# Loading the two large attention tables last, in ten chained pieces

### What does this kernel compute?

```python
def reference(x, ...):                       # x: 8 x 64 x 24 x 24
    x = _L0_conv_ref(x, ...)                 # deformable 3x3: offsets by a conv, bilinear samples, mask, einsum, norm, relu
    x = _L1_conv_ref(x, ...)                 # the same with a residual
    x = _L2_conv_ref(x, ...)                 # two 3x3 convs under a hard mask, residual
    return _L3_conv_ref(x, ...)

def cross_attention(x, wq, bq, wk, bk, wv, bv, gamma):
    q, k, v = conv1x1(x, wq, bq), conv1x1(x, wk, bk), conv1x1(x, wv, bv)
    e_h = jnp.where(diag, -jnp.inf, jnp.einsum('bchw,bckw->bhwk', q, k))
    e_w = jnp.einsum('bchw,bchv->bhwv', q, k)
    att = jax.nn.softmax(jnp.concatenate([e_h, e_w], axis=3), axis=3)
    ...
    return gamma * (out_h + out_w) + x

def _L3_conv_ref(x, ...):
    ctx_channel = cross(spatial_weighted(x, ...))
    ctx_spatial = cross(channel_weighted(x, ...))
    return cross(ctx_spatial + ctx_channel)
```

### What does the change do?

`pick` and `pick1` are taken out of the late arrays. SyncE issues them last of all loads, in pieces of 384 columns over 128 partitions (98 KB), six for `pick` and four for `pick1`, on a semaphore of their own; each piece is issued when the one ahead of it has landed. TensorE waits for all ten just before the first matmul that reads a table, in each attention pass.

```diff
 NEXT = ("woff1", "wdcn1", "xrel1")
+TABLES = ("pick", "pick1")
+PIECE = 384
+TABLE_PIECES = 2 * NG * (2 * GP + 2 * C) // PIECE
...
-        late = [n for n in const if n not in FIRST + SECOND + NEXT + ("wdcn0",)]
+        late = [n for n in const if n not in FIRST + SECOND + NEXT + TABLES + ("wdcn0",)]
...
             sp.dma_start(ublk[0:C, 0:C], a["wqr"]).then_inc(sem("late_loaded"), 16)
+            table_pieces = 0
+            for n in TABLES:
+                table = const[n][:].rearrange("p d g n -> p (d g n)")
+                source = a[n].rearrange("p d g n -> p (d g n)")
+                for first in range(0, table.shape[1], PIECE):
+                    if table_pieces:
+                        sp.wait_ge(sem("tables_loaded"), 16 * table_pieces)
+                    sp.dma_start(table[:, first:first + PIECE], source[:, first:first + PIECE]).then_inc(sem("tables_loaded"), 16)
+                    table_pieces += 1
             sp.wait_ge(sem("att_output"), 1)
...
                 w("lse_split", 2 * x + 2)
+                w("tables_loaded", 16 * TABLE_PIECES)
                 less_sums(x, 0)
```

### What did one profiled run look like?

The page is one execution under the profiler, slowest core; times in us unless marked ns, Lnnn a source line. Parts: engine busy times, 40 slices in busy tenths (PEclk is TensorE's granted clock), DMA queues, the critical chain, the costliest instruction groups (busy, mean ns, idle before and its releaser), DMA issues.

```text
span 136.5 us, 4694 instructions; the slowest of 8 cores (124.9 to 136.5 us)
## 1 busy us (share of the span) xinstructions
PE 111.7 (82%) x2057; PEld 82.8 (61%) x2057; DVE 70.0 (51%) x210; ACT 60.2 (44%) x132; POOL 8.3 (6%) x20
## 2 busy tenths in 40 slices
PE   6937999699999599999989939628999896997700
PEld 2623586467668575777778414518989785785600
DVE  0079826453340838865638870645047638456520
ACT  3064739565440609487714010239924481433600
POOL 8000300000000003000000000000050000030000
PEclk9995599955555559999999995995599999999995
DMA  2994259000000000000000000000000000000001
GB/s 53 233 264 83 28 89 277 4 5 5 2 5 0 0 5 5 0 5 5 5 5 2 5 0 0 0 0 0 0 0 5 0 5 0 5 0 5 5 20 33
DMA packets 4447, 3.96 MB, mean 29 GB/s; under 512 B 2403, under 2 KB 3654, under 8 KB 4424
## 3 DMA queue, kind: packets, MB, share of 16 engines
q1 hardware_dynamic: 4136, 3.52, 10.7%
q10 hardware_dynamic: 288, 0.10, 0.3%
HBM read 3.47 MB, written 0.15 MB: 27 GB/s over the span
## 4 chain that ended last, share of the span: by engine, by line
PE 59%; DVE 21%; issue 5%; DMA 4%; ACT 4%; DVEq 0%; ACTq 0%
PE psum L967 14%; PE psum L901 14%; PE psum L917 6%; DMA params_sb<-params 4%; PE psum L952 4%; PE psum L978 4%; PE psum L1114 3%; PE psum L928 3%; PE psum L1132 1%; PE psum L1166 1%; DVE es L809 1%; DVE st L807 1%; PE psum L1255 1%; PE psum L1223 1%; PE psum L1094 1%
## 5 line engine op out<-in xcount | busy, mean ns | idle before, releaser
L901 PE MATMUL psum<-zero 128*128 128x128 f16 x421 | 33.5, 237 | 0.0
L901 PEld LDWEIGHTS psum<-zero 128*128 128x128 f16 x421 | 27.6, 107 | 6.2 <-issue 2.7
L967 PE MATMUL psum<-prod,zt 30*64 30x42 f32 (+16 forms) x720 | 20.8, 264 | 1.5 <-issue 1.5
L967 PEld LDWEIGHTS psum<-prod,zt 30*64 30x64 f32 x720 | 18.0, 166 | 4.3 <-issue 3.2
L572 DVE TENSOR_SCALAR vy<-ay 128x240 f32<-128x240 f32 (+1 forms) x18 | 4.9, 273 | 15.6 <-ACT ay L408 15.5
L408 ACT ACTIVATE ay<-psum 128x240 f32<-128x240 f32 (+1 forms) x18 | 6.3, 348 | 12.3 <-PE psum L928 12.2
L978 PE MATMUL psum<-wdcn_sb,xq 64*30 64x288 f32 x160 | 8.0, 554 | 3.3 <-DVE xq L566 3.3
L603 DVE TENSOR_TENSOR prod<-vm,ax 128x450 f32<-128x450 f32 (+1 forms) x18 | 9.6, 535 | 2.1 <-PE psum L967 1.1
L917 PE MATMUL psum<-img,w_sb 128*64 128x288 f32 x48 | 8.0, 492 | 2.3 <-DVE img L748 2.3
L417 ACT ACTIVATE ax<-ax 128x450 f32<-128x450 f32 (+1 forms) x18 | 9.2, 508 | 0.6
L414 ACT ACTIVATE ax<-psum 128x450 f32<-128x450 f32 (+1 forms) x18 | 8.5, 474 | 0.6
(11 more groups left out here) (196 smaller groups left out, 156.6 us busy)
## 6 DMA issues: line engine op xcount, KB each, us to landing
wdcn_sb<-wdcn SPq DMA_DIRECT2D x2, 288.0 KB, 5.8
pick_sb<-pick SPq DMA_DIRECT2D x1, 576.0 KB, 6.0
w_sb<-w SPq DMA_DIRECT2D x2, 192.0 KB, 5.1
pick_sb<-pick SPq DMA_DIRECT2D x1, 384.0 KB, 6.2
img<-ximg SPq DMA_DIRECT2D x1, 340.0 KB, 4.8
selp_sb<-selp SPq DMA_DIRECT2D x1, 288.0 KB
out<-result SPq DMA_DIRECT2D x1, 144.0 KB
wk_sb<-wk SPq DMA_DIRECT2D x1, 128.0 KB, 2.5
```

What stands on the lines that cost most here:

```text
L901: last = mm(tile[:, SPARE:512], zero16[:, 0:128], zero16[:, SPARE:512], start=False, stop=True, skip_group_check=True)
L967: last = mm(at(sums[s], (r0 - sums_start(l, s)) * W + ca, [(W, r1 - r0), (1, cb - ca)]), zt[own, cx, k], at(prod[k % 2][own, :], (r0 - fir ...
```

### How fast was the old version?

| | us |
|---|---|
| median of three runs | 138.3 (137.69 to 138.54) |
| the profiled execution | 138.52 |
| its span on the slowest core (5) | 136.5 |
| TensorE busy in the span | 111.7 (82%) |
| VectorE busy | 70.0 (51%) |
| ScalarE busy | 60.2 (44%) |

### Faster or slower?

Change in run time: -4.9%.

The kernel takes 131.5 us (median of 4 runs, 130.32 to 132.96) against 138.42 us before (median of 4, 137.69 to 138.72): a ratio of 0.9507, 95% interval 0.9413 to 0.9601. That is 5% faster, inside the forecast range of 128.0 to 134.5 us and 1.1 us above the forecast.

What follows compares the result with a forecast made beforehand. The slowest core was taken to set the time: core 6's span of 128.6 us plus 2.0 us by which the profiled run exceeded its slowest span gives 130.6, less some tenths for middle cores: 130.4 us, range 128.0 to 134.5.

Steps and rivals of the forecast that it cites:

- That the time lies in the slow cores, not in the work: Slow cores 2 and 5: core 5 should come to run like core 6, 136.5 - 128.6 = 7.9 us less.
- That a hole without a semaphore was a late instruction fetch: Core 5 at 25.1 us: TensorE's 1.15 us idle time was its instruction fetch standing behind the bulk loads.
- That the hole, not the burst, takes the clock down: Core 5 after the start-up loads: the 1.15 us hole sent the granted clock to 0.5 for over 20 us.
- That the length of the burst is what counts: Start-up loads: without the tables, about 3.3 us at 300 GB/s, core 5's burst ends near 21 us, hole small or gone.
- That the new wait is free: TensorE's wait for the tables: ten pieces complete near 50 us, first reader at 107.7 us, so no cost.
- the term for the slowest of the other cores: Slowest span once cores 2 and 5 are mended: 128.6 us, taken from core 6 before the change.
- the relief that the prediction expected for the middle cores: Middle cores: the remaining loads may help them by some tenths of a us.

### Why was the prediction right?

**The main cause.** While the two whole tables were being loaded, a 16 KB packet of the instruction queue, by all signs TensorE's next instructions, came 1.5 to 5.9 us late (core by core, the kernel before against the one after). On two cores TensorE ran dry for about 1.2 us, and there the granted clock then fell to its lower level for over 20 us, which cost some 8 us. The slowest core sets the time, so one such core out of eight is enough. The number that shows it: with an idle time of 1.1 us put by hand into the changed kernel, with hardly any load in flight, three of the eight cores fell to a clock of 0.50 right behind it and spanned 134.6 to 135.7 us, the other five 126.5 to 127.9 us; with 0.4 us none fell (one execution each). And with the tables cut into ten pieces alone, in their old place and without any wait, the kernel took 129.62 us (128.61 to 132.52) beside 136.52 us (131.74 to 140.72) for the kernel before on the same chip.

**That the time lies in the slow cores, not in the work.** Right. The forecast was that the slowest core would come to run like a middle one, 136.5 - 128.6 = 7.9 us less. Core 5 went to 125.4 us and core 2 to 125.9 us, and TensorE's busy time on the slowest core fell from 111.7 to 103.3 us with the same 2057 matmuls.

**That a hole without a semaphore was a late instruction fetch.** Right, as far as traces can show it. The hole stood in front of the same matmul on five cores, and each went on 1.3 to 1.5 us after a 16 KB packet of the instruction queue had landed, at 21.5 us on one core and at 24.8 us on another. With the change that packet lands at 18.9 us on the core that was slowest, and the hole is gone. With whole tables issued last, a core stood still 256 instructions further on, again 1.5 us behind such a packet.

**That the hole, not the burst, takes the clock down.** Right, but not each time. The prediction had it that the hole sent the clock down; the hole made by hand, about as long, did so on three cores of eight in the traced execution. In a second one, not traced, seven of eight cores spanned over 132 us. In the kernel before, the slowest core spanned over 132 us in 15 of the 16 executions measured beside the experiments. How many cores fall, and how early, differs from one execution to the next, so the size of the gain is in part luck: there the kernel before took 136.17 us (median of 9) and 136.52 us (median of 7), not 138.42.

**That the length of the burst is what counts.** Half right, and the one step of the mechanism that needs mending. The prediction said that the tables were 3.3 us of the burst and that without them it would end near 21 us. On core 5 it was over by 20 us (DMA share 0.20 from 19 to 20 us). But with ten pieces issued at once behind the other loads the DMA engines were 0.8 busy up to 26 us, no core had a hole in this part, and the time was 132.06 us. What counts is whether the loads in flight are whole tables or pieces. With whole tables of 576 and 384 KB the packet landed so late that the fixed matmul ran 1.2 to 1.6 us behind it, on five of the eight cores after a wait. With pieces of 98 KB issued in the same place the packet landed 1.8 to 2.8 us ahead of that matmul, with pieces issued last and one at a time 2.6 to 3.5 us, and no core waited. The Trainium skill, in "DMA: Bandwidth & Descriptors", section "Queues, rings and completion order", says that each DMA engine takes turns between queues and drains a whole packet of some descriptors from one before it switches. Whether a whole table makes longer turns of this kind than a piece, no run here shows.

**That the new wait is free.** Right. Ten landings were put at 2.5 us each, in all by 50 us; the pieces followed each other every 2.28 us ((41.2 - 20.7) / 9) and were in by 43 us, 57 us ahead of their reader. But the wait between pieces was not needed either: without it the kernel took 132.06 us with the pieces at the end of the list and 129.62 us with them in the old place.

**The size.** 130.4 us was forecast and 131.5 us measured. Of the missing 1.1 us, 0.7 us is the term for the slowest of the other cores: it was taken as 128.6 us, from core 6, and is now 129.3 us on core 1, whose clock is 0.83, 0.83, 0.80 and 0.86 in the four stretches of 10 us from 60 to 100 us, where core 0 has 1.00, 0.83, 1.00 and 1.00. Another 0.2 us is the relief that the prediction expected for the middle cores, and the last 0.2 us is the median above the profiled execution (131.32 us). The bulk loads are over by 43 us, so these falls don't come from them. The first of them, at 62 us, stands 2 us behind a shorter hole without a semaphore (0.38 us at 60 us), which seven of the eight cores have before and after the change. In four runs the slowest core spanned 128.3 to 131.0 us.

**What stays open.** Why the same hole of 1.1 us takes the clock down on three cores and not on five. Why it then stays down for 24 us: on the other cores TensorE waits for 2.24 us, for ScalarE, at 34 to 40 us, and the clock falls for less than 4 us or not at all. And what it is in a whole table that delays the instruction packet: the amount put in the queues at once or the length of a row (4.6 and 3.1 KB against 768 bytes in a piece). By estimate 0.7 MB of pieces were in flight together (each landed 3.0 us after its issue, one was issued each 0.43 us) and did little harm, which speaks against the mere amount in flight. Only these two tables and one size of piece were tried.

### What carries over to other kernels?

If TensorE stops for about a microsecond with no semaphore to explain it, in the midst of a run of equal matmuls and always at the same one, look at when the instruction packets landed against the bulk loads around them. Cut large transfers that nobody needs soon into pieces of some 100 KB; that alone was enough here, and pacing or moving them was not needed. Moving alone was less sure: two whole tables issued last took 131.05 us in the median, but 137.11 us in one of four runs. And with eight cores and a time set by the slowest, read the spans and clocks core by core first: 5% of the time lay in a hole of 1.2 us on two of them.

### What did the runs show of the hardware that was not expected?

- An idle time of TensorE of 1.1 us can cost 8 us: three of eight cores had a granted clock of 0.50 afterwards, from 26 to 49 us, and spanned 134.6 to 135.7 us, against 126.5 to 127.9 us with the same hole and no fall.
- With whole tables in flight the loads moved at 300 GB/s, with the ten pieces of the same 0.98 MB in flight together at 155 to 167 GB/s, and the DMA engines were 0.8 to 0.9 busy in both. The slower way gave the faster kernel.
- TensorE also stood still for 0.2 to 0.9 us, with no semaphore, long after the bulk loads, at one fixed matmul and 1.3 to 1.5 us after an instruction packet had landed. On all five cores with 0.90 us the clock fell within 2 us.
